# Last stage of a graph and expert kernel: product and sum kept in PSUM, both gathered rows scaled by ScalarE, loads issued ahead of the residual

## The chip, the core and the metric

The kernel runs on one core of a Trainium2 chip. Five engines work side by side, each through its own instructions in order, and meet only through semaphores: PE (TensorE, matrix products), DVE (VectorE), ACT (ScalarE), POOL (GpSimd) and SP (SyncE, which here only issues transfers). Transfers between the DRAM and the on-chip memory (SBUF) are done by 16 DMA engines that all queues share. PE writes into PSUM, eight banks of 128 x 512 float32. The metric is the device time of one execution in microseconds (us), lower is better.

## The reference

```
x = x + gnn(layernorm(x), adj, adj, b)                 # x: 128 x 128 x 256
x = x + ffn(layernorm(x), gate_w, w1, w3, w2, sw1, sw3, sw2)

def gnn(x, W1, W2, b):
    A = einsum('od,bdn->bon', W1, x)
    C = einsum('od,bdn->bon', W2, x) + b[None, :, None]
    return max(relu(A[:, :, None, :] + (C - A)[:, :, :, None]), axis=-1)

def ffn(x, ...):                                        # 16384 rows of 256
    scores = sigmoid(x @ gate_w.T)
    top_scores, top_idx = top_k(scores, 2)              # 2 of 64 experts
    top_scores = 2.5 * top_scores / (top_scores.sum(-1) + 1e-20)
    buf = rows of x placed by expert, 512 slots each
    y = (silu(buf @ w1) * (buf @ w3)) @ w2              # per expert
    routed = sum over the 2 experts of y[expert, slot] * top_scores
    shared = silu(x @ sw1) * (x @ sw3) @ sw2
    return shared + routed
```

Both layers add to the same rows. What the program computes for one row of the output is the input row, plus one number of the graph part that is the same for all 256 columns (the kernel's `neigh`), plus two gathered expert rows times their scores, plus the shared part.

## The kernel before

The 128 tiles of 128 rows go in 32 groups of four (`G`). There are three stages. The first (to about 245 us) normalises the rows, scores them and builds the tables that say which row goes to which expert slot; it stores the normalised rows twice in DRAM, as rows (`xn_rows`) and transposed (`xn_columns`). The second (to about 605 us) runs the 64 experts and stores their results (`slot_rows`). The third, from there to the end, is the one that the change touches.

The third stage makes the output of one group at a time. Buffers are double: `q` is the group's parity, `i` half its number. Each engine runs a software pipeline (`run_stages`) in which step m holds part `a` of group m, part `bb` of group m-1 and part `c` of group m-2, in this order:

- SP, once per step: transposed rows into `xn` (`load`, L406), plain rows into `work_a` (`load_rows`, L394), the finished `res` to the output (`store`, L417, after `res_done`), and the input rows as the next residual into `res` (`load_residual`, L411, which waits in `wait_reuse` until that buffer's store has landed, `out_stored`). SP does these in order, so what stands behind a wait is not issued before it.
- POOL: eight indirect gathers per group from `slot_rows` into `pair_rows` (a view of `work_a`), four row tiles times two experts (L555). A group's gathers wait for `mix_done` of the group two back, whose buffer they fill, and for `slot_set`, the slot numbers, which ACT copies to `slot_now`.
- PE: `bb`: the shared part's two up projections, gate and up, each in two halves, from `xT_hi`/`xT_lo` into banks 2 to 5 (`psS`, three passes per product to keep float32, 24 matmuls through the helper L265), and the graph product `adjT` (L1027) into banks 0 and 1. `c`: the down projection from `h_hi`/`h_lo` (24 matmuls, L265) into banks 6 and 7 (`psY`), after `res_done` of the group before.
- ACT: `a`: `xT_hi` (L686). `bb`: Silu of the gate (L693), `h_hi` (L697). `c`: scores to `tok_now` (L701), the first gathered row times its score plus `neigh` in place (L706, four instructions, `first_done`), the next slot numbers (L711).
- DVE: `a`: `xT_lo`, the remainder (L859). `bb`: Silu times up into `s_hid` (L869), the maximum over the graph product (L873), `h_lo` (L879), `neigh` (L883). `c`: second row times its score plus the first (L890, four), `res` plus that (L896, `mix_done`), `res` plus `psY` (L902, two halves, `res_done`).

## Time and profile before

| | |
|---|---|
| median of 3 runs | 992.91 us (992.09 to 995.49) |
| profiled execution | 995.5 us, of it a span of 993.8 us |
| mean granted PE clock | 0.969 |
| PE / DVE / ACT / POOL busy | 87 / 78 / 62 / 76% of the span |
| DRAM traffic over the span | 246 GB/s |

The span runs from the first instruction to the last. Busy shares are means over all three stages. An instruction's idle time is the time that its engine stood still just before it, with what ended it; "issue" means that the profile shows no semaphore that ended it. Instructions overlap a little in the trace, since an engine starts the next before the last has drained, so a start-to-start distance (pitch) can be shorter than a duration.

### The profile page before, as it was taken

How to read it: one execution, taken by the hardware profiler on the slowest of the kernel's cores; microseconds unless marked ns; L12 is line 12 of the kernel's file. 1: busy time of each engine (PE TensorE's matmuls, PEld its weight loads, DVE VectorE, ACT ScalarE, POOL GpSimd, SP SyncE). 2: the span in 40 equal slices, each digit the busy share in tenths (PEclk: the TensorE clock that was granted, in tenths of full speed). 3: DMA queues.
4: the chain of work that ended last, by engine and by line, in shares of the span. 5: the costliest groups of instructions: out<-in, count | busy, mean ns of one | idle time of the engine just before them, and what ended most of it. 6: DMA issues, size and time to landing. Idle time of an engine off the chain costs nothing.

```text
span 993.8 us, 20247 instructions
## 1 busy us (share of the span) xinstructions
PE 860.5 (87%) x4793; PEld 686.4 (69%) x4809; DVE 774.8 (78%) x1868; ACT 613.6 (62%) x1734; POOL 754.5 (76%) x917
## 2 busy tenths in 40 slices
PE   5878878874799999899999898999889889898874
PEld 4655555551688888788888786777667577676663
DVE  4899999997577777777777675988778588888765
ACT  5889889984566666666766674554455344545432
POOL 5899999995777776777777662777778677777674
PEclk9899999998799999999999999999999899999997
DMA  6667667662588888788888777788888788888784
GB/s 203 221 212 248 224 222 251 223 217 84 168 260 271 268 269 268 244 275 265 272 276 262 252 245 279 229 274 285 280 292 263 230 274 282 274 277 281 236 239 149
DMA packets 156085, 244.49 MB, mean 246 GB/s; under 512 B 16096, under 2 KB 123040, under 8 KB 156064
## 3 DMA queue, kind: packets, MB, share of 16 engines
q1 hardware_dynamic: 131488, 177.11, 51.9%
q0 software_dynamic: 24576, 67.14, 23.9%
q8 instruction: 8, 0.13, 0.1%
q14 instruction: 13, 0.11, 0.0%
HBM read 160.30 MB, written 83.89 MB: 246 GB/s over the span
## 4 chain that ended last, share of the span: by engine, by line
POOL 38%; PE 27%; issue 19%; ACT 7%; DMA 5%; DVE 2%; POOLq 1%; ACTq 0%; DVEq 0%; SPq 0%
POOL work_a L555 25%; PE bank L265 19%; PE bank L980 6%; POOL xn L539 4%; DMA xn<-xn_rows,token_now 3%; ACT pos_junk L589 3%; POOL posdot L482 3%; ACT xn L608 2%; POOL norm L495 1%; POOL seen L509 1%; POOL tagged L521 1%; POOL mask L505 1%; PE bank L944 1%; DVE work_a L751 1%; DMA xn<-xn_rows,token_of 1%
## 5 line engine op out<-in xcount | busy, mean ns | idle before, releaser
L555 POOL DMA_INDIRECT work_a<-slot_rows,slot_now x256 | 285.0, 1113 | 106.7 <-issue 85.9
L539 POOL DMA_INDIRECT xn<-xn_rows,token_now x248 | 253.6, 1022 | 83.6 <-issue 78.2
L751 DVE TENSOR_SCALAR work_a<-slot_iota,rec 128x512 bf16<-128x512 f16 x256 | 103.1, 463 | 13.3 <-ACT pos_junk L589 13.3
L706 ACT ACTIVATE work_a<-work_a,neigh,tok_now 128x256 f32<-128x256 f32 x128 | 66.6, 591 | 75.6 <-DMA work_a<-slot_rows,slot_now 75.2
L829 DVE TENSOR_TENSOR work_b<-work_b,bank 128x512 f32<-128x512 f32 x64 | 44.0, 688 | 83.0 <-PE bank L265 45.6
L265 PE MATMUL bank<-xT_hi,w_hi 128*128 128x512 f32 x256 | 106.9, 418 | 0.6 <-issue 0.5
L265 PE MATMUL bank<-xT_hi,sw_hi 128*128 128x512 f32 x256 | 100.5, 392 | 2.8 <-DVE xT_lo L859 2.8
L265 PE MATMUL bank<-xT_hi,w_lo 128*128 128x512 f32 x256 | 101.1, 395 | 0.0
L265 PE MATMUL bank<-xT_lo,w_hi 128*128 128x512 f32 x256 | 100.0, 391 | 0.0
L265 PE MATMUL bank<-xT_lo,sw_hi 128*128 128x512 f32 x256 | 100.0, 391 | 0.0
L265 PE MATMUL bank<-xT_hi,sw_lo 128*128 128x512 f32 x256 | 99.6, 389 | 0.0
L980 PE MATMUL bank<-ident,xn 128*128 128x128 f32 x512 | 77.0, 294 | 22.3 <-DMA xn<-xn_rows,token_of 12.3
L821 DVE TENSOR_TENSOR xT_lo<-bank,xT_hi 128x512 fp32r<-128x512 f32 x128 | 82.1, 681 | 15.8 <-ACT xT_hi L647 15.3
L1027 PE MATMUL bank<-work_a,adjT 128*128 128x512 f32 x128 | 67.5, 653 | 30.7 <-DMA work_a<-xn_rows 30.5
L890 DVE SCALAR_TENSOR_TENSOR work_a<-work_a,tok_now 128x256 f32<-128x256 f32 x128 | 57.9, 483 | 45.1 <-ACT work_a L706 44.8
L265 PE MATMUL bank<-sw_hi,h_hi 128*128 128x256 f32 x256 | 85.0, 332 | 9.1 <-DVE res L902 9.1
L980 PEld LDWEIGHTS bank<-ident,xn 128*128 128x128 f32 x512 | 67.4, 209 | 28.6 <-issue 14.5
L936 PE MATMUL bank<-gateT,work_b 128*128 128x64 f32 x512 | 67.3, 287 | 22.6 <-ACT work_b L584 22.6
L936 PEld LDWEIGHTS bank<-gateT,work_b 128*128 128x128 f32 x512 | 62.8, 200 | 29.3 <-ACT work_b L584 29.3
L647 ACT ACTIVATE xT_hi<-bank 128x512 fp32r<-128x512 f32 x128 | 69.6, 595 | 19.8 <-PE bank L980 18.8
L686 ACT ACTIVATE xT_hi<-xn 128x1024 fp32r<-128x1024 f32 x32 | 33.7, 1056 | 72.9 <-DMA xn<-xn_columns 72.9
L944 PE MATMUL bank<-work_a,tagged 128*128 128x512 bf16 x240 | 70.9, 393 | 8.3 <-DVE work_a L751 6.5
(123 smaller groups left out, 2411.7 us busy)
## 6 DMA issues: line engine op xcount, KB each, us to landing
slot_rows<-x_in SPq DMA_DIRECT2D x64, 512.0 KB, 4.3
work_a<-in_L_ffn_w_dram SPq DMA_DIRECT2D x192, 128.0 KB, 2.8
x_in<-in_x_dram SPq DMA_DIRECT2D x32, 512.0 KB, 3.8
xn_rows<-xn SPq DMA_DIRECT2D x32, 512.0 KB, 4.6
xn_columns<-work_b SPq DMA_DIRECT2D x32, 512.0 KB, 5.2
xn<-xn_columns SPq DMA_DIRECT2D x32, 512.0 KB, 5.5
work_a<-xn_rows SPq DMA_DIRECT2D x32, 512.0 KB, 6.8
res<-in_x_dram SPq DMA_DIRECT2D x32, 512.0 KB, 4.3
```

The lines of the kernel that those rows point to most:

```text
L265: last = pe.matmul(ps, wv, mv_, start=(n == 0), stop=(n == len(products) - 1))
L539: pool.indirect_dma_start(out=rows[q][:, s, :], out_offset=None, in_=xn_dram, in_offset=bass.IndirectOffsetOnAxis(ap=now[:, s:s + 1], axis ...
L555: pool.indirect_dma_start(out=pair_rows[q][:, k, :], out_offset=None, in_=y_dram, in_offset=bass.IndirectOffsetOnAxis(ap=slot_now[q][:, k: ...
L647: act.activation(xT_hi[q][:, ch], psT[ch][:], ACT.Copy).then_inc(rT_hi_done[q], 1)
L706: act.activation(pair_rows[q][:, TOPK * t, :], pair_rows[q][:, TOPK * t, :], ACT.Identity, bias=neigh[q][:, t:t + 1], scale=tok_now[q][:, ...
L751: dve.tensor_scalar(at_pos[q][:, k, :], slot_iota[:], rec[q][:, k:k + 1], None, ALU.is_equal)\
L821: dve.tensor_tensor(xT_lo[q][:, ch], psT[ch][:], xT_hi[q][:, ch].bitcast(F32), ALU.subtract).then_inc(rT_lo_done[q], 1)
L890: dve.scalar_tensor_tensor(pair_rows[q][:, TOPK * t, :], pair_rows[q][:, TOPK * t + 1, :], tok_now[q][:, 1, t:t + 1], pair_rows[q][:, TOPK ...
L936: last = pe.matmul(psL[:, t * E:(t + 1) * E], xT[q][:, ch, t * P:(t + 1) * P], gateT[:, ch, :], start=(ch == 0), stop=(ch == C - 1))
L944: last = pe.matmul(psTab[:], tagged[q][:, k].rearrange("p a e -> p (a e)"), at_pos[q][:, k, :], start=False, stop=False)
L980: last = pe.transpose(psT[ch][:, s * P:(s + 1) * P], rows[q][:, s, ch::C], ident[:])
L1027: pe.matmul(psA[j][:], adjT[:], xn_rows[q][:, 2 * j:2 * j + 2, :].rearrange("p t n -> p (t n)"), start=True, stop=True).then_inc(gnn_done[ ...
```

## The change

On DVE, the product Silu times up is written back into its own PSUM bank (3 or 5) instead of to `s_hid` in SBUF, and `h_hi` and `h_lo` read it there. The sum of a group is formed in `psY`: per half (two row tiles) first row plus bank, second row plus bank, `res` plus bank into `res`; `first_added` and `mix_done` chain the three. ACT scales the second gathered row too, in place, with its own `second_done`. PE waits for each of banks 2 to 5 apart: the gate banks for the Silu, the up banks for `h_lo` of the group before, where it waited before for both products once. SP issues the transposed and the plain rows right behind the store, ahead of the residual, in each step for one group further than before, with two of them ahead of the loop. POOL waits for twice the count of `mix_done`. Line numbers in the middle stretch move by 9 to 13.

```
@@ -76,6 +76,15 @@
         engine.wait_ge(sems[0], (i + 1) * n)
     elif not (isinstance(i, int) and i == 0):
         engine.wait_ge(sems[1], i * n)
+
+
+def wait_before_part(engine, sems, at, n, part):
+
+    i, q = at
+    if q == 1:
+        engine.wait_ge(sems[0], i * n + part)
+    elif not (isinstance(i, int) and i == 0):
+        engine.wait_ge(sems[1], (i - 1) * n + part)
 
 
 def wait_reuse(engine, sem, i, n):
...
@@ -276,7 +285,6 @@
         neigh_max = sb2("neigh_max", [P, G], F32)
         neigh = sb2("neigh", [P, G], F32)
         s_silu = [work_b[q][:, 0:1024].rearrange("p (s t) -> p s t", s=SH) for q in range(2)]
-        s_hid = [work_b[q][:, 1024:2048].rearrange("p (s t) -> p s t", s=SH) for q in range(2)]
 
         x2_loaded = sem2("x2_loaded")
         xn_loaded = sem2("xn_loaded")
...
@@ -425,14 +434,16 @@
                 load_residual(0, 0)
                 load_residual(0, 1)
                 load(1, 0)
+                load(1, 1)
+                load_rows(1, 0)
 
                 def step(c):
                     i, q = c
+                    store(i, q)
+                    if not isinstance(i, int) or i + 2 < NG // 2:
+                        load(i + 2, q)
                     if not isinstance(i, int) or 2 * i + q + 3 < NG:
-                        load(i + 1 + q, 1 - q)
-                    if not isinstance(i, int) or i + 1 < NG // 2:
-                        load_rows(i + 1, q)
-                    store(i, q)
+                        load_rows(i + 1 + q, 1 - q)
                     if not isinstance(i, int) or i + 1 < NG // 2:
                         load_residual(i + 1, q)
 
...
@@ -548,7 +559,7 @@
 
 
                 def step(i, q):
-                    wait_reuse(pool, mix_done[q], i, 1)
+                    wait_reuse(pool, mix_done[q], i, 2)
                     pool.wait_ge(slot_set[q], i + 1)
                     pass_waits(pool, passed["pool"])
                     for k in range(K2):
...
@@ -694,18 +705,22 @@
                         wait_reuse(act, sy_done[q], i, 2)
                         for s in range(SH):
                             act.wait_ge(shid_done[q], SH * i + s + 1)
-                            act.activation(h_hi[q][:, s], s_hid[q][:, s, :], ACT.Copy).then_inc(sh_hi_done[q], 1)
-                    if c:
-                        i, q = c
-                        wait_reuse(act, two_done[q], i, G)
+                            act.activation(h_hi[q][:, s], psS[s][1][:], ACT.Copy).then_inc(sh_hi_done[q], 1)
+                    if c:
+                        i, q = c
+                        wait_reuse(act, second_done[q], i, G)
                         act.activation(tok_now[q][:], tok_all[:, 2 * i + q], ACT.Copy).then_inc(tok_set[q], 1)
                         act.wait_ge(neigh_done[q], i + 1)
                         act.wait_ge(tok_set[q], i + 1)
                         act.wait_ge(pair_gathered[q], 16 * K2 * (i + 1))
-                        for t in range(G):
-                            act.activation(pair_rows[q][:, TOPK * t, :], pair_rows[q][:, TOPK * t, :],
-                                           ACT.Identity, bias=neigh[q][:, t:t + 1],
-                                           scale=tok_now[q][:, 0, t:t + 1]).then_inc(first_done[q], 1)
+                        for j in range(2):
+                            for t in (2 * j, 2 * j + 1):
+                                act.activation(pair_rows[q][:, TOPK * t, :], pair_rows[q][:, TOPK * t, :],
+                                               ACT.Identity, bias=neigh[q][:, t:t + 1],
+                                               scale=tok_now[q][:, 0, t:t + 1]).then_inc(first_done[q], 1)
+                            for t in (2 * j, 2 * j + 1):
+                                act.activation(pair_rows[q][:, TOPK * t + 1, :], pair_rows[q][:, TOPK * t + 1, :],
+                                               ACT.Copy, scale=tok_now[q][:, 1, t:t + 1]).then_inc(second_done[q], 1)
                         if not isinstance(i, int) or i + 1 < NG // 2:
 
                             act.activation(slot_now[q][:], slot_all[:, 2 * i + 2 + q, :], ACT.Copy)\
...
@@ -861,12 +876,10 @@
                                           ALU.subtract).then_inc(x2T_lo[q], 1)
                     if bb:
                         i, q = bb
-                        wait_reuse(dve, sh_lo_done[q], i, SH)
-                        wait_reuse(dve, sh_hi_done[q], i, SH)
                         for s in range(SH):
                             dve.wait_ge(ssilu_done[q], SH * i + s + 1)
                             dve.wait_ge(su_done[q], SH * i + s + 1)
-                            dve.tensor_tensor(s_hid[q][:, s, :], s_silu[q][:, s, :], psS[s][1][:], ALU.mult)\
+                            dve.tensor_tensor(psS[s][1][:], s_silu[q][:, s, :], psS[s][1][:], ALU.mult)\
                                 .then_inc(shid_done[q], 1)
                         for j in range(G // 2):
                             dve.wait_ge(gnn_done[q], G // 2 * i + j + 1)
...
@@ -876,7 +889,7 @@
                         wait_reuse(dve, sy_done[q], i, 2)
                         for s in range(SH):
                             dve.wait_ge(sh_hi_done[q], SH * i + s + 1)
-                            dve.tensor_tensor(h_lo[q][:, s], s_hid[q][:, s, :], h_hi[q][:, s].bitcast(F32),
+                            dve.tensor_tensor(h_lo[q][:, s], psS[s][1][:], h_hi[q][:, s].bitcast(F32),
                                               ALU.subtract).then_inc(sh_lo_done[q], 1)
                         dve.wait_ge(gmax_done[q], G // 2 * (i + 1))
                         wait_reuse(dve, first_done[q], i, G)
...
@@ -884,22 +897,22 @@
                             .then_inc(neigh_done[q], 1)
                     if c:
                         i, q = c
-                        dve.wait_ge(tok_set[q], i + 1)
-                        for t in range(G):
-                            dve.wait_ge(first_done[q], G * i + t + 1)
-                            dve.scalar_tensor_tensor(pair_rows[q][:, TOPK * t, :],
-                                                     pair_rows[q][:, TOPK * t + 1, :],
-                                                     tok_now[q][:, 1, t:t + 1], pair_rows[q][:, TOPK * t, :],
-                                                     ALU.mult, ALU.add).then_inc(two_done[q], 1)
-                        dve.wait_ge(res_loaded[q], 16 * (i + 1))
-                        dve.wait_ge(two_done[q], G * (i + 1))
-                        dve.tensor_tensor(res[q][:], res[q][:], pair_rows[q][:, 0::TOPK, :], ALU.add)\
-                            .then_inc(mix_done[q], 1)
                         for j in range(2):
+                            total = psY[j][:].rearrange("p (t n) -> p t n", t=2)
+                            k0 = 2 * j * TOPK
                             dve.wait_ge(sy_done[q], 2 * i + j + 1)
-                            dve.wait_ge(mix_done[q], i + 1)
-                            half = res[q][:, 2 * j:2 * j + 2, :].rearrange("p t n -> p (t n)")
-                            dve.tensor_tensor(half, half, psY[j][:], ALU.add).then_inc(res_done[q], 1)
+                            dve.wait_ge(first_done[q], G * i + 2 * j + 2)
+                            dve.tensor_tensor(total, pair_rows[q][:, k0:k0 + 2 * TOPK:TOPK, :], total, ALU.add)\
+                                .then_inc(first_added[q], 1)
+                            dve.wait_ge(second_done[q], G * i + 2 * j + 2)
+                            dve.wait_ge(first_added[q], 2 * i + j + 1)
+                            dve.tensor_tensor(total, pair_rows[q][:, k0 + 1:k0 + 2 * TOPK:TOPK, :], total, ALU.add)\
+                                .then_inc(mix_done[q], 1)
+                            if j == 0:
+                                dve.wait_ge(res_loaded[q], 16 * (i + 1))
+                            dve.wait_ge(mix_done[q], 2 * i + j + 1)
+                            dve.tensor_tensor(res[q][:, 2 * j:2 * j + 2, :], res[q][:, 2 * j:2 * j + 2, :], total,
+                                              ALU.add).then_inc(res_done[q], 1)
 
                 for q in range(2):
                     dve.wait_ge(y_done[q], 2 * (E // 2))
...
@@ -1014,10 +1027,9 @@
                         i, q = bb
                         pe.wait_ge(x2T_hi[q], i + 1)
                         pe.wait_ge(x2T_lo[q], i + 1)
-                        wait_before(pe, ssilu_done, bb, SH)
-                        wait_before(pe, shid_done, bb, SH)
                         for s in range(SH):
-                            for k, done in enumerate((sg_done, su_done)):
+                            for k, (free, done) in enumerate(((ssilu_done, sg_done), (sh_lo_done, su_done))):
+                                wait_before_part(pe, free, bb, SH, s + 1)
                                 three_passes(pe, psS[s][k][:], [
                                     ((sw13_hi[:, k, ch, s], sw13_lo[:, k, ch, s]),
                                      (xT_hi[q][:, ch], xT_lo[q][:, ch])) for ch in range(C)]).then_inc(done[q], 1)
```

What a step of SP holds before, in the loop (each wait is carried by the row ahead of the transfer; 0 and 1 are buffer numbers):

```order
L406 ISA [waits x2T_lo1,x2T_hi1]
L406 DMA xn1<-xn_columns 128x1024
L394 ISA [waits gnn_done0]
L394 DMA work_a0<-xn_rows 128x4x256
L417 ISA [waits res_done0]
L417 DMA out_0_dram<-res0 128x4x256
...
L411 ISA [waits out_stored0]
L411 DMA res0<-in_x_dram 128x4x256
...
L406 ISA [waits x2T_lo0,x2T_hi0]
L406 DMA xn0<-xn_columns 128x1024
```

And now:

```order
L426 ISA [waits res_done0]
L426 DMA out_0_dram<-res0 128x4x256
...
L415 ISA [waits x2T_lo0,x2T_hi0]
L415 DMA xn0<-xn_columns 128x1024
L403 ISA [waits gnn_done1]
L403 DMA work_a1<-xn_rows 128x4x256
...
L420 ISA [waits out_stored0]
L420 DMA res0<-in_x_dram 128x4x256
```

The wait for `out_stored` stood between a store and the two loads behind it; it now stands behind them.

A step of DVE from `h_lo` to the end of part `c`, before:

```order
L879 TENSOR_TENSOR h_lo0<-work_b0,h_hi0 128x512 [waits sh_hi_done0,sy_done0]
L879 TENSOR_TENSOR h_lo0<-work_b0,h_hi0 128x512 [waits sh_hi_done0]
...
L890 SCALAR_TENSOR_TENSOR work_a1<-work_a1,tok_now1 128x256 [waits first_done1,tok_set1]
L890 SCALAR_TENSOR_TENSOR work_a1<-work_a1,tok_now1 128x256 [waits first_done1] x3
L896 TENSOR_TENSOR res1<-res1,work_a1 128x1024 [waits two_done1,res_loaded1]
L902 TENSOR_TENSOR res1<-res1,bank6 128x512 [waits mix_done1,sy_done1]
L902 TENSOR_TENSOR res1<-res1,bank7 128x512 [waits mix_done1,sy_done1]
```

And now:

```order
L892 TENSOR_TENSOR h_lo0<-bank3,h_hi0 128x512 [waits sh_hi_done0,sy_done0]
L892 TENSOR_TENSOR h_lo0<-bank5,h_hi0 128x512 [waits sh_hi_done0]
...
L905 TENSOR_TENSOR bank6<-work_a1,bank6 128x512 [waits first_done1,sy_done1]
L909 TENSOR_TENSOR bank6<-work_a1,bank6 128x512 [waits first_added1,second_done1]
L914 TENSOR_TENSOR res1<-res1,bank6 128x512 [waits mix_done1,res_loaded1]
L905 TENSOR_TENSOR bank7<-work_a1,bank7 128x512 [waits first_done1,sy_done1]
L909 TENSOR_TENSOR bank7<-work_a1,bank7 128x512 [waits first_added1,second_done1]
L914 TENSOR_TENSOR res1<-res1,bank7 128x512 [waits mix_done1]
```

Seven instructions of part `c` became six, and each of the six, like both of `h_lo`, has one operand in a PSUM bank; before, only the two of L902 had.

## Rows read from the trace of the kernel before

**Rows 1.** The chain that ended last, 612 to 983 us alone, shares by line
```profile
by line: POOL work_a L555 67.7%; issue 31.3%; DMA work_a<-slot_rows,slot_now 0.8%; POOLq L308 0.6%; POOLq L67 0.3%; POOLq L89 0.1%
```

**Rows 2.** Groups by line, 612 to 983 us: busy us, mean ns, idle before
```profile
L555 POOL DMA_INDIRECT work_a<-slot_rows,slot_now x256 | 285.0, 1113 | 106.7 <-issue 85.9 <-DMA slot_rows<-x_in 20.8
...
L706 ACT ACTIVATE work_a<-work_a,neigh,tok_now 128x256 f32<-128x256 f32 x124 | 64.5, 591 | 67.2 <-DMA work_a<-slot_rows,slot_now 66.8 <-ACT tok_now L701 0.2
...
L686 ACT ACTIVATE xT_hi<-xn 128x1024 fp32r<-128x1024 f32 x30 | 31.7, 1057 | 72.9 <-DMA xn<-xn_columns 72.9
```

**Rows 3.** Timeline of POOL: start us, us, what: first gather, undisturbed ones, last
```profile
612.03 0.94 POOL L555 DMA_INDIRECT work_a<-slot_rows,slot_now  x1 [20.84 <-DMA slot_rows<-x_in]
...
663.01 0.94 POOL L555 DMA_INDIRECT work_a<-slot_rows,slot_now  x1 [0.30 <-issue]
664.26 0.95 POOL L555 DMA_INDIRECT work_a<-slot_rows,slot_now  x1 [0.30 <-issue]
...
981.95 0.94 POOL L555 DMA_INDIRECT work_a<-slot_rows,slot_now  x1 [0.30 <-issue]
```

**Rows 4.** The chain, 765 to 780 and 930 to 945 us: two long gaps
```profile
770.45 3.92 issue
...
935.04 4.87 issue
```

**Rows 5.** Timeline of POOL: four lengthened gathers and, last, one that is not
```profile
642.09 1.20 POOL L555 DMA_INDIRECT work_a<-slot_rows,slot_now  x1 [0.31 <-issue]
...
668.01 1.40 POOL L555 DMA_INDIRECT work_a<-slot_rows,slot_now  x1 [0.30 <-issue]
669.71 1.22 POOL L555 DMA_INDIRECT work_a<-slot_rows,slot_now  x1 [0.30 <-issue]
671.23 1.92 POOL L555 DMA_INDIRECT work_a<-slot_rows,slot_now  x1 [0.30 <-issue]
673.45 0.95 POOL L555 DMA_INDIRECT work_a<-slot_rows,slot_now  x1 [0.31 <-issue]
```

**Rows 6.** Timeline of DVE beside the gathers of the group before
```profile
641.24 1.23 DVE L859 TENSOR_TENSOR xT_lo<-xn,xT_hi 128x1024 fp32r<-128x1024 f32 x1
...
667.90 1.28 DVE L879 TENSOR_TENSOR h_lo<-work_b,h_hi 128x512 fp32r<-128x512 f32 x2
...
669.24 1.84 DVE L890 SCALAR_TENSOR_TENSOR work_a<-work_a,tok_now 128x256 f32<-128x256 f32 x4
671.11 1.22 DVE L896 TENSOR_TENSOR res<-res,work_a 128x1024 f32<-128x1024 f32 x1
672.44 1.28 DVE L902 TENSOR_TENSOR res<-res,bank 128x512 f32<-128x512 f32 x2
```

**Rows 7.** Timeline of PE: start of a step; start of a later one and of its next
```profile
669.43 0.40 PE L265 MATMUL bank<-xT_hi,sw_hi 128*128 128x512 f32 x1
...
727.83 0.40 PE L265 MATMUL bank<-xT_hi,sw_hi 128*128 128x512 f32 x1
...
737.81 0.40 PE L265 MATMUL bank<-xT_hi,sw_hi 128*128 128x512 f32 x1
```

**Rows 8.** Stretches: us, PE, PEld, DVE, ACT, POOL busy, PE clock, DMA share, GB/s
```profile
612.00:983.00 371.00, 331.22 (x1649) 257.30 (x1648) 290.57 (x471) 171.04 (x344) 285.00 (x256) 0.97 0.83 266
...
800.00:850.00 50.00, 47.65 (x240) 37.26 (x239) 40.57 (x68) 24.87 (x50) 39.65 (x35) 1.00 0.89 289
```

**Rows 9.** Timeline of SP's queue and ACT, one turn of the load loop
```profile
732.28 0.40 SPq L417 DMA_DIRECT2D out_dram<-res  x1
...
736.95 0.35 SPq L406 DMA_DIRECT2D xn<-xn_columns  x1
...
743.52 1.06 ACT L686 ACTIVATE xT_hi<-xn 128x1024 fp32r<-128x1024 f32 x1 [4.65 <-DMA xn<-xn_columns]
```

**Rows 10.** Timeline of ACT and DVE behind the last gather
```profile
985.00 2.07 ACT L706 ACTIVATE work_a<-work_a,neigh,tok_now 128x256 f32<-128x256 f32 x4 [8.42 <-DMA work_a<-slot_rows,slot_now]
...
987.70 1.23 DVE L896 TENSOR_TENSOR res<-res,work_a 128x1024 f32<-128x1024 f32 x1
989.02 1.28 DVE L902 TENSOR_TENSOR res<-res,bank 128x512 f32<-128x512 f32 x2
```

More of the change, by code:

```diff
@@ L288, in build @@
         first_done = sem2("first_done")
+        second_done = sem2("second_done")
         pair_gathered = sem2("pair_gathered")
@@ L298, in build @@
         sy_done = sem2("sy_done")
-        two_done = sem2("two_done")
+        first_added = sem2("first_added")
         mix_done = sem2("mix_done")
```

## The prediction

> **What bounds the kernel now.** Only the third stage is touched, so I read it alone, from the first gather to the last, in this order: the chain of work, the groups by line, POOL's timeline beside DVE's, then the floors of the other engines and of the transfers.
>
> The chain lies on POOL's gathers and the gaps between them for nearly the whole stretch [rows 1]. The first gather starts at 612.03 and the last ends at 981.95 + 0.94 = 982.89 us [rows 3]: 370.9 us for 32 groups of eight, or 11.59 us a group. An undisturbed gather takes 0.945 us and the next starts 1.25 us after it [rows 3], so 256 of them would take 320 us. What the other 51 us are can be counted. The busy time is 285.0 us [rows 2], where 256 x 0.945 is 241.9: 43.1 us of lengthening. The idle time of 85.9 us before gathers [rows 2] is 255 gaps of 0.30 (77) and two long gaps, 3.6 and 4.6 us above 0.30 [rows 4], 8.2 in sum. 320 + 43.1 + 8.2 is 371. No time is left for a wait for `mix_done`: POOL waits for nobody and sets the pace.
>
> The 43.1 us come in a pattern. The gather at 671.23 lasts 1.92, to 673.15, and L896 beside it ends at 672.33: 0.82 earlier. That at 642.09 ends at 643.29, and L859 ends at 642.47: 0.82. That at 668.01 ends at 669.41; the first of the two L879 ends about 668.58 (each is some 0.68 long): 0.83 [rows 5, 6]. So a gather has a point about 0.13 us after its start that it passes only when a DVE instruction with two operands in SBUF has ended. The gather at 673.45 lies within L902, which has one operand in PSUM, and takes 0.95 [rows 5, 6]. I gave each of the 105 lengthened gathers of the stage to the instruction that held it: L896 27 gathers, 19.2 us; L879 28, 12.3; L890 27, 5.1; L859 23, 6.3; rows 5 and 6 show one of each.
>
> **The change part by part.** The product in PSUM takes an SBUF operand from L879, and L890 and L896 are replaced by instructions with a PSUM operand. Of the four lines that hold gathers, only L859 stays. POOL loses 19.2 + 12.3 + 5.1 = 36.6 us of holding.
>
> What L859 then costs is the first unknown. It is 1.22 us long and the gathers' points stand 1.25 us apart, so met at random it catches one nearly always, for half its length: 0.6 us a group, 19 us in all. L896 has the same length and did cost 19.2. L859 itself cost only 6.3, because it follows L896, which lines the gathers up. With L896 gone I take 19, and keep 6.3 as the lower end. The upper end, every time the full length, is 32 x 1.1 = 35.
>
> So the stage's pace is 320 + 8.2 + 19 = 347 us, 10.85 a group, against 370.9: a gain of 23.7. By the ends for L859 it is 36.4 or 8.
>
> That needs all others to keep 10.85 us. PE's quickest step is 737.81 - 727.83 = 9.98 us [rows 7]. The split wait costs it nothing: the first up bank is wanted only after the six matmuls into the gate bank, and `h_lo` of the group before is done before the step begins (669.18 against 669.43) [rows 6, 7].
>
> DVE: before, part `c` was 1.84 + 1.23 + 1.28 with 0.1 between, 4.4 us [rows 6]. Now it is six instructions like L902's (0.68, or 0.60 where the next does not depend on it), four of them followed by a dependent one with 0.1: 4 x 0.78 + 0.60 + 0.68 = 4.4. That PSUM is also written, no row shows in this form; between 0.60 and 0.78 each it is 3.6 to 4.7 a group. Its step stays near 9.3: DVE is busy 290.6 us in the stretch [rows 8], 9.1 a group.
>
> ACT: four more scalings of 0.52 [a quarter of 2.07 in rows 10], 2.1 us a group, on an engine that is busy 171 of 371 us [rows 8], 5.3 a group. It idles 67 us for gathers and 73 for transposed rows [rows 2], 4.4 a group, so this is covered. But POOL's release comes later. Before, `mix_done` came at 985.00 to 988.93, 3.9 us behind the start of the first scaling [rows 10]. Now it is behind the last scaling and one addition: 4.15 + 0.1 + 0.68 = 4.93. With a landing of 985.00 - 982.89 = 2.1 us behind the last gather [rows 3, 10], the next gathers of that buffer could start 7 us behind it, plus at most about a microsecond of semaphore, and they are due after 10.3. Price: none, while a landing takes under 4 us.
>
> SP: from store to transposed load goes 736.95 - 732.28 = 4.7 us, and to its use 11.2 [rows 9]. The load now follows the store within about a microsecond, so a loop of 21.5 us for two steps (11.2 and a further step from use to store) becomes some 17.5, or 8.8 a step. Before, at about 10.7, it would have blocked a pace of 10.3; now it does not. By itself it gains nothing, since POOL waited for nobody. Of what was moved, only the residual comes later, by two issues of 0.35, and is not used for two steps.
>
> Tail: behind the last gather, scaling to last addition took 990.30 - 985.00 = 5.3 us [rows 10]; now 4.93 + 0.1 + 0.68 = 5.7. Plus 0.4.
>
> **The rivals.**
> A, forecast: POOL paces at 10.85. The profiled execution of 995.5 goes to 995.5 - 23.7 + 0.4 = 972.2; the median of before lies 2.6 lower, so 969.6, rounded 970. Its own range is 957 to 977.
> B, something else paces close behind. With less slack, PE at 9.98, DVE at 9.3 and transfers together may not give 10.85. A group moves 266 GB/s x 371 us / 32 = 3.08 MB; the best stretch gave 289 GB/s at a share of 0.89 [rows 8], which is 10.7 us a group. If the mean stays at 275, it is 11.2, a gain of 12.5 and a time of 981. For it: the share is 0.83 to 0.89 already. Against: 0.89 is not full. The upper end for L859 ends here too (985).
> C, the gathers stay as long, because it is not the second SBUF operand that holds them, or writing PSUM holds them too. POOL's 43 us stay, the tail adds 0.4: 993. Against it stands the gather at 673.45; for it, that no row has such an instruction with its output in PSUM.
> D, slower: POOL begins to wait for `mix_done`. The place is a group's first gather. With a landing L, two groups take one group's gathers (10.3) and L + 4.93 + at most 1.13: a pace of 8.2 + L/2. It decides from L = 5.3 and is slower than 11.59 from L = 6.8; more loads in flight beside the gathers would do that. At L = 7.6 it is 12.0 a group, 13 us more, 1006. Against it: ACT's idle time for gathers is 67 us in all, 2 a group.
>
> **How the numbers follow.** A 0.62, B 0.22 (977 to 988), C 0.08, D 0.05, and 0.03 for better than 957 (L859 hits less than before, and other waits go too). The prediction is A's 970. The range of 957 to 985 takes in A and most of B, about 0.81. A difference under 0.3%, 3 us, can't be told from none. Faster by more: A, B and the remainder, 0.87. Within: C and a rest, 0.07. Slower: D, 0.06.
>
> **What would show it.** The gathers' mean falls from 1113 ns to about 1020 (0.945 + 19/256), and every lengthened one ends 0.82 behind the line that was L859. The chain stays on POOL with gaps of 0.30; ACT's idle time before the transposed rows' copy falls from 73 us to under 20; PE's busy share rises. It is wrong if gathers are held by instructions with a bank among their operands (C), if gaps at a group's first gather exceed 0.30 with additions into banks 6 and 7 as releaser (D), or if the chain goes over PE and transfers (B).

## The result and the profile after

The changed kernel takes 988.13 us at the median (983.15 to 995.02), the kernel before 992.91 (986.80 to 1000.99), 13 runs each: a ratio of 0.9944, interval 0.9918 to 0.9970. That is 5 us faster, clear of the noise, where 23 were forecast, with a range of 957 to 985. A second measurement of the same kernel gave 985.93 us and 0.9940 (0.9914 to 0.9966).

The profiled execution took 988.2 us, with a span of 986.5. I read it in the order in which the forecast was made. First the chain that ended last, from 612 to 976 us alone, shares by line:

```profile
by line: DMA work_a<-slot_rows,slot_now 23.5%; issue 22.3%; POOL work_a L566 19.9%; DVE bank L909 8.9%; DVE bank L905 7.2%; DVE bank L882 3.7%; ACT work_a L718 2.5%; DVE xT_lo L874 2.4%; DVE h_lo L892 1.8%; DVE neigh_max L886 1.6%; ACT work
```

Before, this chain was POOL's gathers and its own gaps and nothing else [rows 1]. Now the largest part is the landing of the gathers, and DVE's additions into banks 6 and 7 (L905, L909) stand in it. Then the groups by line, 606 to 976 us (busy us, mean ns, idle before):

```profile
L566 POOL DMA_INDIRECT work_a<-slot_rows,slot_now x256 | 259.1, 1012 | 117.3 <-issue 76.8 <-DMA slot_rows<-x_in 20.9 <-DVE bank L909 19.6
L274 PE MATMUL bank<-sw_hi,h_hi 128*128 128x256 f32 x253 | 82.4, 326 | 26.2 <-DVE res L914 26.0
L718 ACT ACTIVATE work_a<-work_a,neigh,tok_now 128x256 f32<-128x256 f32 x124 | 67.4, 590 | 68.0 <-DMA work_a<-slot_rows,slot_now 66.6 <-ACT tok_now L712 0.7
L697 ACT ACTIVATE xT_hi<-xn 128x1024 fp32r<-128x1024 f32 x32 | 33.3, 1044 | 1.5 <-DMA xn<-xn_columns 1.5
```

Beside [rows 2]: the gathers' mean fell from 1113 to 1012 ns, and their lengthening from 43 us to 259.1 - 241.9 = 17. ACT no longer waits for transposed rows (73 us before, 1.5 now). But POOL, which waited for nobody, now waits for L909, the addition that releases a buffer, and PE 26 us for the last addition (L914). ACT still idles 67 us for gathers; by the waits view that is now 17 waits where it was 27, so each is longer.

One turn of the loop that now holds POOL back (gathers land, ACT scales them, DVE adds them, the buffer is free for the gathers two groups on), in POOL's, SP's, ACT's and DVE's timelines: the last gather of a group, the three transfers issued around it, the first scaling, the releasing addition, and the gather that had waited for it.

```profile
826.49 1.37 POOL L566 DMA_INDIRECT work_a<-slot_rows,slot_now  x1 [0.30 <-issue]
...
826.08 0.40 SPq L426 DMA_DIRECT2D out_dram<-res  x1
826.72 0.35 SPq L415 DMA_DIRECT2D xn<-xn_columns  x1
827.27 0.80 SPq L403 DMA_DIRECT2D work_a<-xn_rows  x1
...
834.14 1.09 ACT L718 ACTIVATE work_a<-work_a,neigh,tok_now 128x256 f32<-128x256 f32 x2 [5.17 <-DMA work_a<-slot_rows,slot_now]
...
838.27 0.70 DVE L909 TENSOR_TENSOR bank<-work_a,bank 128x512 f32<-128x512 f32 x1
...
839.85 1.79 POOL L566 DMA_INDIRECT work_a<-slot_rows,slot_now  x1 [2.00 <-DVE bank L909]
```

From the end of the last gather (827.86) to its first use are 6.3 us, from there to the end of L909 4.8, and to the released gather another 0.9. The store, the transposed rows and the plain rows, 1.5 MB, were issued within 2.0 us around that last gather (826.08 to 828.07). How the transfer engines were shared then is in the transfer view of 828 to 834 us (queue, packets, MB, share of the 16 engines):

```profile
q1 hardware_dynamic: 1165, 1.54, 81.2%
q0 software_dynamic: 129, 0.36, 18.7%
```

The gathers' queue (q0) got 19% of the engines and moved 0.36 MB, less than three gathers of 0.13 MB in the time in which POOL issued five.

The ledger of the stage (us; "landing" is the median lag from last gather to first scaling over the groups in which ACT waited for it, 28 of 32 before, 18 and 17 in the two profiles of the changed kernel; "held" the gathers' lengthening by DVE, "waits" POOL's waits at group starts, "long gaps" those of [rows 4]; each counted over the 256 gathers):

| | first to last gather | held | waits | long gaps | landing | median of all runs |
|---|---|---|---|---|---|---|
| before | 370.9 | 43.0 | 0 | 8.2 | 2.8 | 992.9 |
| forecast | 347.2 | 19 | 0 | 8.2 | under 4 | 970 |
| changed kernel | 355.5 | 17 | 12.3 | 6.4 | 5.3 | 988.1 |
| the same again | 357.4 | 19 | 16.0 | 2.2 | 5.6 | 985.9 |

For the changed kernel the landing column covers little more than half of the groups. The times at which the gathers' semaphores rose, also in the traces, give the landing of every group. In the changed kernel long and short ones take turns for most of the stage: the 12 groups with both loads issued in the 3.5 us before their last gather ended landed 5.1 to 6.3 us after it, the other 20 1.8 to 4.0 (repetition: 13 groups at 5.4 to 6.2, 19 at 1.8 to 3.8). The median of all 32 hides it: 3.2 us, against 2.7 before.

The profile of before began its first gather of the stage at 612.0 us; the ten others that I have of kernels of this study began it between 613.5 and 618.8, with no edit ahead of the stage. The two profiles of the changed kernel have 618.8 and 613.9. So the stage's own stretch tells more than the span. But the 370.9 us of before are one profile too: from the median of all its runs, 992.9 us, the 1.7 us outside the span, the tail of 10.9 and a start of 613.5 to 618.8 leave 361 to 367 us for the stretch (an estimate). The old arithmetic with the new load order, measured below, had 365.2, with 38 us held. The gain that was there to be had may be some us less than the 23.7 forecast; no second profile of before was taken.

### The profile page after: what moved, and what is told of

Read it like the earlier page. It is cut to its first block, busy times and chain, and to the rows that moved or that the text cites. A ratio compares the mean times of both kernels' runs of the same rounds, so it can differ in the third digit from the quotient of the medians.

```text
span 986.5 us, 20278 instructions
## 1 busy us (share of the span) xinstructions
PE 863.6 (88%) x4809; PEld 693.6 (70%) x4809; DVE 765.2 (78%) x1836; ACT 661.8 (67%) x1862; POOL 731.7 (74%) x917
## 4 chain that ended last, share of the span: by engine, by line
PE 24%; POOL 22%; issue 17%; DMA 15%; DVE 12%; ACT 9%; POOLq 1%; ACTq 0%; DVEq 0%; SPq 0%
PE bank L274 16%; DMA work_a<-slot_rows,slot_now 9%; POOL work_a L566 7%; POOL xn L550 6%; PE bank L993 5%; DMA xn<-xn_rows,token_now 4%; DVE bank L909 3%; ACT pos_junk L600 3%; POOL posdot L493 3%; DVE bank L905 3%; ACT xn L619 2%; DVE bank L882 1%; POOL norm L506 1%; POOL seen L520 1%; PE bank L949 1%
## 5 line engine op out<-in xcount | busy, mean ns | idle before, releaser
L566 POOL DMA_INDIRECT work_a<-slot_rows,slot_now x256 | 259.1, 1012 | 117.3 <-issue 76.8
L718 ACT ACTIVATE work_a<-work_a,neigh,tok_now 128x256 f32<-128x256 f32 x128 | 69.5, 590 | 74.3 <-DMA work_a<-slot_rows,slot_now 72.8
L905 DVE TENSOR_TENSOR bank<-work_a,bank 128x512 f32<-128x512 f32 x64 | 44.4, 694 | 59.7 <-ACT work_a L718 59.7
L957 PE MATMUL bank<-work_a,tagged 128*128 128x512 bf16 x256 | 74.6, 395 | 7.2 <-DVE work_a L766 6.3
L274 PEld LDWEIGHTS bank<-sw_hi,h_hi 128*128 128x128 f32 x256 | 51.9, 203 | 40.5 <-issue 40.5
L674 ACT ACTIVATE h_hi<-work_b 128x512 fp32r<-128x512 f32 x64 | 40.5, 632 | 51.5 <-DVE work_b L844 51.5
```

Source lines behind the costliest of these rows:

```text
L274: last = pe.matmul(ps, wv, mv_, start=(n == 0), stop=(n == len(products) - 1))
L566: pool.indirect_dma_start(out=pair_rows[q][:, k, :], out_offset=None, in_=y_dram, in_offset=bass.IndirectOffsetOnAxis(ap=slot_now[q][:, k: ...
L718: act.activation(pair_rows[q][:, TOPK * t, :], pair_rows[q][:, TOPK * t, :], ACT.Identity, bias=neigh[q][:, t:t + 1], scale=tok_now[q][:, ...
L905: dve.tensor_tensor(total, pair_rows[q][:, k0:k0 + 2 * TOPK:TOPK, :], total, ALU.add)\
L957: last = pe.matmul(psTab[:], tagged[q][:, k].rearrange("p a e -> p (a e)"), at_pos[q][:, k, :], start=False, stop=False)
```

## The experiments

### The changed kernel again

No edit.

> The changed kernel once more, for how far one profile of it can be trusted. In its first profile the stretch from the first to the last gather of the last stage took 355.5 us (before: 370.9), the gathers' lengthening was 17 us (before: 43) and POOL waited some 10 us more at group starts. All theories expect these three within 4 us, and the 6.7 us that the second stage ended later than in the profile of before to be gone or of the other sign, since nothing there was changed. If the second stage ends late again by 5 us or more, the change costs something ahead of the last stage, and the rest is to be told from there.

985.93 us, stretch 357.4, held 19 us, waits 16.0; the first gather at 613.9 us. The readings of the stage hold within the 4 us expected, and the late start did not come back: nothing shows it to be part of the change.

### The old order of the loads under the new arithmetic

```
@@ sync, last stage
                 load(1, 0)
-                load(1, 1)
-                load_rows(1, 0)
...
                     i, q = c
-                    store(i, q)
-                    if not isinstance(i, int) or i + 2 < NG // 2:
-                        load(i + 2, q)
-                    if not isinstance(i, int) or 2 * i + q + 3 < NG:
-                        load_rows(i + 1 + q, 1 - q)
+                    if not isinstance(i, int) or 2 * i + q + 3 < NG:
+                        load(i + 1 + q, 1 - q)
+                    if not isinstance(i, int) or i + 1 < NG // 2:
+                        load_rows(i + 1, q)
+                    store(i, q)
```

> The changed kernel with the load order of before (transposed and plain rows behind the residual, which waits for the store to land). Theory 1: what took the rest of the gain is the loop from a group's last gather over its landing, scalings and additions to the release of the buffer, and the landing grew to 6 to 7 us because store, transposed and plain rows now go out together just ahead of the last gathers. Then here the lag from last gather to first scaling is back at 2 to 4 us, POOL's waits at group starts are gone, and the loop over the loads sets about 10.9 us a group: stretch of 350 us, total some 5 us under the changed kernel. Rival 2: the transfers as a whole are the limit (3.08 MB a group at 277 to 290 GB/s), whatever their order: the lag stays above 5 us, the stretch at 355 or more, the total that of the changed kernel. Rival 3: the early loads were what brought the gain: the stretch goes back towards 370.

974.38 us, ratio 0.9822 (0.9786 to 0.9858): 12 us under the changed kernel's 985.93, where about 5 were expected. The stretch is 347.7 us, held 17, waits 5.0 (none were expected), long gaps 6.3, landing 2.7 over the 13 groups in which ACT waited for more than 0.3 us. By the semaphores no group landed later than 4.4 us behind its last gather. Groups by line of that stage, 612 to 985 us:

```profile
L716 ACT ACTIVATE work_a<-work_a,neigh,tok_now 128x256 f32<-128x256 f32 x128 | 69.6, 591 | 22.7 <-DMA work_a<-slot_rows,slot_now 20.8 <-ACT tok_now L710 1.2
L695 ACT ACTIVATE xT_hi<-xn 128x1024 fp32r<-128x1024 f32 x30 | 31.8, 1060 | 67.1 <-DMA xn<-xn_columns 67.1
```

ACT is back to waiting 67 us for transposed rows, and the program is 12 us quicker: the 67 us were idle time of an engine off the path. The stretch is the one forecast for the whole change (347.2), in part by luck, since the 5.0 us of waits were not in the sum and the holds and long gaps came out 4 us smaller. In the totals the arithmetic alone brings 18 us, and the early loads took 12 of them back. Theory 1 stands; rival 2 (transfers as such) and rival 3 (early loads as the gain) fall.

### The new order of the loads under the old arithmetic

```
@@ sync, last stage, of the kernel before
                 load(1, 0)
+                load(1, 1)
+                load_rows(1, 0)
...
                     i, q = c
+                    store(i, q)
+                    if not isinstance(i, int) or i + 2 < NG // 2:
+                        load(i + 2, q)
...
-                    store(i, q)
```

> The kernel before with only the new order of the loads. Theory 1: POOL set the pace by its own gathers and their lengthening (43 us), so nothing is gained: stretch of 371 us plus up to 5 for a longer landing of the gathers, total within 5 us of before. Rival 3, the early loads brought the gain: stretch about 356, total 7 us or more under before. Idle time of ACT before the transposed rows' copy falls from 73 us to under 5 in either case.

992.35 us, ratio 0.9996 (0.9969 to 1.0023): nothing. The stretch is 365.2 us, held 38, waits 0, landing 5.1. The early loads lengthen the landing here too (13 of 32 groups over 5 us, 2 before), but POOL's pace of 11.4 us a group leaves room for it. The stretch is 6 us shorter and the total is not: its first gather began at 615.2 us, 3 later than in the profile of before, and what else differs is within a profile's scatter. The idle time of ACT before the transposed rows' copy was 17.6 us, not under 5 as expected.

### The same order, issued after the landing

```
@@ sync, last stage, of the changed kernel
                     store(i, q)
+                    if not isinstance(i, int) or 2 * i + q + 1 < NG:
+                        sp.wait_ge(pair_gathered[1 - q], 16 * K2 * (i + 1 + q))
+                        pass_waits(sp, passed["sp"])
                     if not isinstance(i, int) or i + 2 < NG // 2:
                         load(i + 2, q)
```

> The changed kernel with its own order of transfers, but behind each store SP first waits until the gathers then under way have landed, and only then issues the transposed and the plain rows. The number, size and order of transfers stay. Theory 1 (what delays the landing is that the two loads of 512 KB each go out beside the store just before the last gathers): the lag from last gather to first scaling, 5.3 us at the median where ACT waits for it in the changed kernel, falls to 2.5 to 3.5, POOL's waits at group starts from 12 to 16 us to under 6, stretch 346 to 351 us, total 974 to 978, near the kernel with the old order (974.4). Rival 5, it is the residual's place or the store alone that delays it: the lag stays above 4.5 and the total at 985 or more.

969.83 us, ratio 0.9770 (0.9731 to 0.9809). A wait more, and 16 us less than the changed kernel's 985.93. Stretch 341.7, held 14, waits 0.4, landing 3.5. One group in the timelines of POOL, SP and ACT: the last gather, the store beside it, the first scaling 3.5 us behind the gather's end, and only then the loads and the residual.

```profile
870.66 1.98 POOL L569 DMA_INDIRECT work_a<-slot_rows,slot_now  x1 [0.30 <-issue]
...
870.86 0.40 SPq L426 DMA_DIRECT2D out_dram<-res  x1
...
876.09 1.09 ACT L721 ACTIVATE work_a<-work_a,neigh,tok_now 128x256 f32<-128x256 f32 x2 [2.34 <-DMA work_a<-slot_rows,slot_now]
...
876.36 0.35 SPq L415 DMA_DIRECT2D xn<-xn_columns  x1
876.93 0.37 SPq L403 DMA_DIRECT2D work_a<-xn_rows  x1
877.57 0.37 SPq L420 DMA_DIRECT2D res<-in_x_dram  x1
```

Order, number and size of the transfers are those of the changed kernel, and the store is still issued beside the last gathers, so the store alone does not make the landing long. What costs is what is issued behind it before the gathers have landed. The residual stands behind the two loads and was held back with them (in the changed kernel it goes out some 2.5 us after the last gather), so its share is not told apart from theirs by any run. The time is better than expected (974 to 978); the loads are still early enough that ACT waits only 23 us for transposed rows.

### Releasing the buffer in halves

```
@@ gpsimd, last stage
-                    wait_reuse(pool, mix_done[q], i, 2)
+                    if not (isinstance(i, int) and i == 0):
+                        pool.wait_ge(mix_done[q], 2 * i - 1)
                     pool.wait_ge(slot_set[q], i + 1)
...
                     for k in range(K2):
+                        if k == K2 // 2 and not (isinstance(i, int) and i == 0):
+                            wait_reuse(pool, mix_done[q], i, 2)
+                            pass_waits(pool, passed["pool"])
@@ scalar, part c: the copy of the next slot numbers moves ahead of the scalings
```

> The changed kernel with the buffer of the gathered rows released in halves: a group's first four gathers wait for the first half's additions only, the last four for the second's, and the slot numbers are copied ahead of the scalings. That takes some 2.5 us out of the loop from last gather to release and changes no transfer. Theory 1: POOL's waits at group starts go away and the stretch falls to about 345 to 348 us (256 gathers at 1.25, 17 of lengthening, 8 of long gaps), total some 8 us under the changed kernel. Rival 2, transfers are the limit: stretch stays at 355, and the time that POOL does not wait at group starts turns up as later landings. A rival 4, that ACT with its second scaling is the limit, expects no change either.

967.69 us, ratio 0.9751 (0.9719 to 0.9784). The stretch is 339.8 us, held 13, long gaps 7.1, no waits at group starts. No transfer was changed, and 8 of the 32 groups still land more than 5 us behind their last gather, but the loop is short enough to bear it. This cuts the other side of the same loop, and again the loss is gone. Rivals 2 and 4 fall: the DMA engines moved 289 GB/s at a share of 0.91 (617 to 957 us), more than the 276 to 279 of the changed kernel, and ACT does the same work.

### Both: halves, with the old order of the loads

The split release with the edit of the second experiment.

> The split release (967.7 us, stretch 339.8) with the load order of before. The loop from store over the transposed load to the next but one store was 21.5 us for two steps before, and additions and scalings no shorter since. If that loop is real, it sets 10.8 us a group: stretch 345 to 348, total 973 to 976, and the early loads are worth some 6 us once the release is out of the way. If the loads' place has no value of its own: stretch 340, total 968.

976.31 us, ratio 0.9840 (0.9809 to 0.9870): 9 us more than the split release. Stretch 343.7, waits 2.2. So the early loads do have a value, once the release is out of the way: ACT waits 57 us for transposed rows here and 6 in the split release. The stretch shows only 4 of the 9 us (345 to 348 was expected), so the loop over the loads is real but its size not settled by this profile. The two edits, of the loads and of the release, belong together, and the old order gains nothing from the split release (974.4 and 976.3): the early loads cost 12 us with the late release and bring 9 with the early one.

### Waiting for the gathers in halves as well

```
@@ of the split release: two semaphores for the landing, first and second four gathers
-                            .then_inc(pair_gathered[q], 16)
+                            .then_inc(pair_gathered[2 * k // K2][q], 16)
...
                         for j in range(2):
+                            act.wait_ge(pair_gathered[j][q], 8 * K2 * (i + 1))
```

> The split release, and ACT also waits for each half of a group's gathers apart, so that the first half is scaled while the second is still gathered. In the stretch POOL was already without waits in the split release, so nothing changes there (338 to 342 us). Behind the last gather only two tiles are left to scale and add: 2 to 3 us less in the tail, total 965 to 966. If more goes (total under 962), landings still held POOL somewhere in the split release.

The copy of the next slot numbers moves ahead of the second half's scalings. 958.98 us, ratio 0.9649 (0.9619 to 0.9679), the fastest here: 27 to 29 us under the two measurements of the changed kernel, 34 under before. Its gathers, by line:

```profile
L570 POOL DMA_INDIRECT work_a<-slot_rows,slot_now x256 | 258.5, 1010 | 98.7 <-issue 72.0 <-DMA slot_rows<-x_in 20.9 <-DVE bank L912 4.0
```

The stretch is 336.2 us: 320 for the gathers themselves and 16 held by the one subtraction with two SBUF operands. From last gather to end of span the time fell from 11.8 us (split release) to 8.9, as expected. The total fell by more, under the 962 named ahead, and not for the reason named there, since POOL had no waits in the split release: the two long gaps of 7.1 us are gone, of which 3.6 us went to more holding. I have no cause for that.

### Do two SBUF operands hold the gathers?

Two runs, both on the split release. Each adds two DVE instructions per group behind the last addition, reading tiles that are idle in this stage and feeding nothing:

```
@@ vector, behind part c
+                        wait_reuse(dve, extra_done[q], i, 2)
+                        for n in range(2):
+                            dve.tensor_tensor(work_b[q][...], posdot[:], pos_junk[:], ALU.add).then_inc(extra_done[q], 1)   # two operands
...
+                            dve.reduce_max(work_b[q][...], posdot[:], AX.X).then_inc(extra_done[q], 1)                      # or: one
```

> The split release with two additional DVE additions per group at the end of its step, 128x512 float32 each, both operands and the result in SBUF (idle tiles; they feed nothing). Theory L (a gather stops at a point 0.13 us behind its start while a DVE instruction with two SBUF operands runs): the gathers' lengthening rises from 13 us by 8 to 20 us, each of the new ones ending 0.82 us behind an addition's end, and since POOL sets the pace here the total rises by about as much, 8 to 20 us. Rival L0 (the lengthening of before came from something else that went with those instructions): lengthening stays at 13 us, the total rises by at most 5 us for a DVE that is 1.3 us a group busier. The run with one operand is the counterpart.

> The counterpart of the run with two additional two-operand additions: in the same place two maxima over 128x512 float32 with one operand in SBUF, about as long, feeding nothing. There, 25 gathers were held by the additions (9.0 us), but the lengthening in all was 11.0 us and not 13 plus 8, and the total 965.5. Theory L, holding needs two SBUF operands: no gather is held by a maximum, only by the subtraction for the low part of the transposed rows, total of lengthening 10 to 17 us. Rival L0, any DVE instruction at that place holds them: 20 or more gathers end 0.82 us behind a maximum. For the total both expect 964 to 970.

With two operands: 965.52 us, 0.9730 (0.9700 to 0.9759). With one: 966.24 us, 0.9748 (0.9709 to 0.9788). DVE's and POOL's timelines of the first, then of the second:

```profile
805.60 1.28 DVE L923 TENSOR_TENSOR work_b<-posdot,pos_junk 128x512 f32<-128x512 f32 x2
806.81 1.22 DVE L879 TENSOR_TENSOR xT_lo<-xn,xT_hi 128x1024 fp32r<-128x1024 f32 x1
...
806.38 1.33 POOL L571 DMA_INDIRECT work_a<-slot_rows,slot_now  x1 [0.30 <-issue]
808.01 0.95 POOL L571 DMA_INDIRECT work_a<-slot_rows,slot_now  x1 [0.30 <-issue]
```

```profile
847.61 1.27 DVE L923 TENSOR_REDUCE work_b<-posdot 128x8 f32<-128x512 f32 x2
848.80 1.21 DVE L879 TENSOR_TENSOR xT_lo<-xn,xT_hi 128x1024 fp32r<-128x1024 f32 x1
...
848.27 0.95 POOL L571 DMA_INDIRECT work_a<-slot_rows,slot_now  x1 [0.30 <-issue]
849.52 1.31 POOL L571 DMA_INDIRECT work_a<-slot_rows,slot_now  x1 [0.30 <-issue]
```

The second addition ends at 806.88 and the gather beside it at 807.71: 0.83 later. Of the 256 gathers 25 were held so by an addition, 9.0 us in all. With a maximum of nearly the same length in the same place none was: the gather at 848.27 begins while it runs and takes its 0.95 all the same, and the next, at 849.52, is held by the subtraction behind it (850.01 to 850.83). That is theory L, by an instruction put in for the purpose. The maximum writes only eight columns, so the pair alone leaves its small output as another reason; L902 of the kernel before, which writes 128x512 and has one SBUF operand, held nothing either [rows 5, 6].

But the second half of the expectation failed. I had added: 13 us held, plus 8 to 20, and the total up by as much. Held in all are 11.0 us, and 11.0 with one operand, and both totals, 965.5 and 966.2 us, are as good as the split release's 967.7. What the traces suggest is that a held gather shifts all that follow, so that the next two-operand instruction meets them elsewhere: with the additions, the subtraction L879 holds 5 gathers for 1.9 us, with the maxima 27 for 11.0. In both runs the group starts are 10.4 us apart nearly throughout: engine orders and gathers fell into one fixed step.

## Why the prediction was wrong, point by point

**What bounds the kernel.** Right. POOL's issue, lengthened by DVE instructions with two operands in SBUF, set the pace, and 43 us of it were theirs. That the removed lines would give back most of it was right as well: 24 us forecast, 26 and 24 measured (43.0 to 17 and 19).

**The rule against it.** The Trainium skill ("SBUF — State Buffer", section "Who interferes with whom") infers that descriptor generation is not held by a `tensor_tensor` with two SBUF operands. It also says that such an instruction contends with a GpSimd instruction that reads SBUF. The runs agree with the second and not with the first: a gather is held near its start until such an instruction ends, and nobody who took the inference for these gathers would have found the 26 us. Case C fell: instructions that write PSUM did not hold one gather.

**The term of L859.** 19 us was taken, between 6.3 and 35; it measured 17 and 19, and 11 to 17 in the other kernels with the new arithmetic, the one with added additions apart. Met at random was a fair middle, but the last two runs, 9.0 us of new holds with the sum still at 11.0, show that such holds do not add up, and suggest that they are a matter of phase.

**DVE, PE, ACT.** Priced at nothing, and right: L905, L909 and L914 took 687 to 697 ns each, with PSUM written or not, the new split wait of PE never ended last for long (0.4 us in all for its weight loads, `h_lo`), and 2 us more of ACT a group were covered. They do lengthen the way from first scaling to release, from 3.9 to 4.8 us, as the forecast had it (4.93).

**SP: the step that failed.** The text says of the early loads: "By itself it gains nothing, since POOL waited for nobody." It priced the move at zero and looked only at what waits behind the moved transfers. What they run beside was not priced. The two loads of 0.5 MB now ran beside the last gathers of 12 or 13 of the 32 groups, and these landed 5 to 6 us after the last one instead of the 2.7 of a median group before. The same text says of the release "Price: none, while a landing takes under 4 us", and took 2.1 us for the landing from the very tail of the kernel, where no load is under way: a place that could not show it. With the old order under the new arithmetic the kernel takes 974.4 us, inside the range, and with the loads issued behind the landing 969.8: 12 to 16 us are the price of that step.

The trace of before did show it, in the three groups where both loads happened to go out ahead of the last gather's end. In the first of them that end is at 784.19 us, the residual and both loads had been issued by then, and the first scaling came 6.3 us later:

```profile
781.81 0.37 SPq L411 DMA_DIRECT2D res<-in_x_dram  x1
782.76 0.35 SPq L406 DMA_DIRECT2D xn<-xn_columns  x1
783.31 0.37 SPq L394 DMA_DIRECT2D work_a<-xn_rows  x1
...
783.24 0.95 POOL L555 DMA_INDIRECT work_a<-slot_rows,slot_now  x1 [0.30 <-issue]
...
790.47 2.08 ACT L706 ACTIVATE work_a<-work_a,neigh,tok_now 128x256 f32<-128x256 f32 x4 [9.38 <-DMA work_a<-slot_rows,slot_now]
```

By the semaphores these three groups landed 4.3, 5.7 and 6.3 us behind their last gather, and the other 29 within 4.0. Transfers issued ahead of a last gather had their price on view there.

**Rival D** named the place, the loop and its arithmetic. Its pace of 8.2 + L/2 gives, for landings of 5.3 to 6.3 us, 10.9 to 11.3 us a group; in the changed kernel the ten groups from 816.88 to 930.13 us, with no long gap among them, start 11.3 us apart. The sign named for it, a first gather that waits for an addition into banks 6 or 7, is what the profile shows. I had it only as the way to slower than before, with 0.05, from L = 6.8. Between 5.3, where it decides, and 6.8 it takes away part of the gain, and no case held that. **Case B** came nearest in size (981) with another cause: it blamed the transfers' capacity, and the split release moved 289 GB/s where the changed kernel moved 277.

**The working from 972.2 to 988.2** for the profiled execution: 8.3 us in the stretch (waits 12.3, less 2 us of holds and 2 us of long gaps that were in the sum and did not come), 6.7 us of a later start that the repetition did not show, and 1.0 in the tail. **The tail** was forecast 0.4 longer and came out 12.3 us against 10.9, 1.4 longer. The missing microsecond is the last group's landing: its first scaling starts 3.2 us behind the last gather, where it was 2.1. Why the last landing was longer stays open.

## What to carry to other kernels

When an edit issues transfers earlier, ask not only who waits behind them but what is in flight beside them: loads of 1 MB, used 6 to 12 us after their issue, doubled the landing of the gathers that everybody waited for in every other group, and one additional wait that held them back was worth 16 us. Shorten a buffer's loop on the release side (halves) before feeding it faster; here the same early loads cost 12 us with the late release and brought 9 with the early one. And take a latency for a busy stretch from that stretch, not from the end of the kernel, and look at its longest values and at what was in flight then: the median over all groups moved only from 2.7 to 3.2 us here.

## What the runs showed of the hardware that was not expected

- An indirect gather on POOL (0.945 us undisturbed) stops at a point 0.13 us after its start while a DVE instruction with two SBUF operands runs, and ends 0.82 us after it; an instruction with one of its operands in PSUM, or with one operand in all, does not stop it. The holds do not add up: 25 new ones of 9.0 us left the sum at 11.0.
- The two long gaps of a stage come before its 114th and its 226th gather (counting from 1, in the middle of a group), 112 apart, 1.1 to 5.3 us each, in the last stage of every kernel here but one, and at the same two counts in the expert stage of every kernel here. In the kernel with two more landing semaphores, the eight gathers of a group split four and four between them, they were absent from the last stage. The cause stays open; nothing was tried on it.
